# A block of attention, recurrence and FFN on eight cores: tiles of 416 and 256 tokens instead of three of 256, and one slot table instead of three

## The chip, the cores and the metric

The kernel runs on the 8 cores of one Trainium2 chip, with no traffic between them. Cores 0 to 3 work on the first batch element, 4 to 7 on the second; each core owns 512 of the 2048 tokens. Times are device microseconds of the slowest core. TensorE is called PE, VectorE DVE, ScalarE ACT, GpSimd POOL and SyncE SP here.

## The reference

```python
# x (2, 2048, 512); d = 512, 16 heads of 32, windows of 128
def cond(E, y, w):      # modulated, demodulated projection
    ys = y / sqrt(512)
    d = rsqrt(einsum('bi,io->bo', ys * ys, w * w) + 1e-8)
    return einsum('bsi,io->bso', E * ys[:, None, :], w) * d[:, None, :]

def attn(x, w_qkv, w_out):   # each block of 128 queries sees its own and the previous block of keys
    q, k, v = split(x @ w_qkv)                 # 16 heads x 32
    s = q @ concat(k_prev, k_own).T / sqrt(32) # query i: keys i+1 .. i+128 of the 256
    return concat_heads(softmax(mask(s)) @ concat(v_prev, v_own)) @ w_out

def rnn(x, h0, Wx, Wh, b):   # over the 2048 tokens
    xp = x @ Wx + b
    h[t] = tanh(xp[t] + h[t-1] @ Wh)
    return h

x = x + attn(cond(x, cond_1024, w_cond), w_qkv, w_out)
x = x + relu(rnn(x, cond_1024) @ W1 + b1) @ W2 + b2
```

## The kernel before

A core computes its 512 own tokens (four blocks of 128 queries) and what these need of the tokens ahead of them. The recurrence is run in parallel pieces, each warmed up over 32 tokens (`WARM`), so x after attention is also needed for the 32 tokens before the core's own; these 32 are the halo queries, in the block ahead of the first own one. Their keys reach one block further back.

fp32 products are made of rounded fp32r parts: a number is split into hi (rounded by ACT) and lo (the rest, by DVE), and a product is three matmuls, hi·hi, hi·lo and lo·hi (`three`, L1168). Every result that goes on into a product is thus read from PSUM twice: by ACT (hi) and then by DVE (lo); only then its buffer is free. There are two such work buffers in PSUM (`work_bank`), used in turn.

**Items.** A tile is 256 tokens (two blocks; `NT` = 3 tiles, 768 tokens). Its items are xT (x transposed and scaled, `turn`, L1174), cT (conditioned x, transposed), k, q, v, then out (the product with w_out), x1T (x plus attention, transposed) and xp (its product with W_x). xT, cT, k, q, xp and x1T come as two halves of the feature chunks (xT0, xT1), v and out by block. A half of cT, k, q or xp is 24 matmuls of 256 columns (`product`, L1182; its first chunk's own loop, L1193 to L1198, waits for the first half of the operand, then the second), a v or out item 12 matmuls of 512 columns (`rows`; L1234 to L1238 for out).

**Units.** A unit of attention is one block of 128 queries and four heads: scores (12 matmuls, L1285), select and maximum (DVE, `max_of`, L912 to L914), exp (ACT, four instructions, L702), reciprocal of the sums (DVE, L919), scaling of the probabilities (POOL, L551), their transposes (PE, L1295), two masks into SBUF (DVE, `mask`, L928 and L930), and the product with v (PE, 16 matmuls, L1312). The first tile has the units of its second block alone, all 128 queries of it, though only 32 of them are used later. That makes 5 blocks x 4 = 20 units.

**Slots.** What stands in a slot is written by hand in three tables (`FIRST`, `MID`, `ENDING`), one for each tile. In slot s, PE issues scores of unit s, the transposes of unit s - 4 (`LAG_T`) and the product with v of unit s - 5 (`LAG_V`), then the slot's items. DVE does the maximum, rests of xT and x1T, the reciprocal of unit s - 1, the masks of unit s - 4, and then the other rests. ACT does oT and the items that come soon (xT, x1T, xp), the exp, then the other roundings. Each table has five slots after its last unit, so that all units of a tile are through before the next tile's begin. ENDING has no next tile to prepare.

**Ahead of the slots.** SP loads x and the weights; POOL squares w_cond (L540) and PE sums the squares (L1264) for the demodulation; then cT, k, q and v of the first tile run on PE. Weights are split into hi and lo whole, w_cond and w_qkv by ACT and DVE, w_out and w_x by ACT and POOL (L545). Behind the slots come the scan (35 steps, L1361 and L1366) and the FFN (L1170 to L1172 again), which the change leaves as they are.

## Time and profile before

| | us |
|---|---|
| median of three runs | 433.4 (430.98 to 433.47) |
| profiled execution, time | 433.54 |
| its span, slowest core (6) | 431.7 |
| start and sums of squares | 0 to 15.7 |
| cT, k, q, v of the first tile | 15.7 to 39.8 |
| slots of the first tile (`FIRST`) | 39.8 to 76.8 |
| slots of the second (`MID`) | 76.8 to 132.5 |
| slots of the last (`ENDING`), to the last scores, and after | 132.5 to 159.9, to 194.4 |
| scan | 194.4 to 333.6 |
| FFN | 333.6 to 431.7 |

The stages follow one another on PE, so their lengths add up to the span; the bounds are the first instructions of a stage in the timeline. The eight cores do the same work, with spans from 422.9 to 431.7 us.
### The profile page before, as it was taken

The page shows a single profiled execution, that of the slowest core. Times are in us where ns is not written, and L with a number is a line of the kernel's source. Part 1 is how long each engine was busy: PE and PEld are TensorE (multiplying, and loading weights), DVE is VectorE, ACT ScalarE, POOL GpSimd, SP SyncE. Part 2 cuts the span into 40 slices and gives each one's busy share as a digit, 9 for nine tenths or more (in the row PEclk, how much of TensorE's full clock was granted, in tenths as well). Part 3 has the DMA queues.
Part 4 walks back from the last instruction along what each step waited for, and adds up shares of the span by engine and source line. Part 5 has one row for each costly group of instructions (what it writes and reads, how often), then busy time and mean ns, then how long its engine had stood idle before and what let it go on. Part 6 is the DMA issues. An engine that isn't in the chain of part 4 may idle for free.

```text
span 431.7 us, 7602 instructions; the slowest of 8 cores (422.9 to 431.7 us)
## 1 busy us (share of the span) xinstructions
PE 401.4 (93%) x2970; PEld 356.8 (83%) x2970; DVE 256.8 (59%) x748; ACT 185.4 (43%) x576; POOL 47.7 (11%) x43
## 2 busy tenths in 40 slices
PE   2999899999998988779999999999999999999993
PEld 2698788788876975579999999999999888888872
DVE  2754554587643574425888888888888862233321
ACT  4455522275313553125566555655666522222120
POOL 4204510032100225000000000000000140000000
PEclk9999999999999995888999999999999999999998
DMA  6963000000001930006500000000000100000002
GB/s 181 309 138 106 3 2 2 0 2 2 2 2 36 323 131 0 2 0 202 192 0 2 2 0 2 2 0 2 2 1 2 26 0 0 2 0 2 0 1 103
DMA packets 11466, 19.19 MB, mean 44 GB/s; under 512 B 3936, under 2 KB 3936, under 8 KB 10912
## 3 DMA queue, kind: packets, MB, share of 16 engines
q1 hardware_dynamic: 10816, 18.38, 13.7%
q8 instruction: 25, 0.41, 0.4%
q0 software_dynamic: 80, 0.26, 0.4%
q14 instruction: 17, 0.14, 0.1%
q10 hardware_dynamic: 528, 0.00, 0.1%
HBM read 17.59 MB, written 1.05 MB: 43 GB/s over the span
## 4 chain that ended last, share of the span: by engine, by line
PE 85%; DVE 5%; ACT 4%; issue 2%; DMA 2%; POOL 0%; SPq 0%; DVEq 0%; ACTq 0%
PE ps L1361 23%; PE ps L1170 13%; PE ps L1172 12%; PE ps L1171 12%; PE ps L1366 8%; PE ps L1285 2%; PE ps L1295 2%; PE ps L1312 2%; ACT probs L702 2%; DMA stage_probs<-w_cond 2%; PE ps L1264 2%; PE ps L1234 2%; PE ps L1235 1%; PE ps L1348 1%; PE ps L1238 1%
## 5 line engine op out<-in xcount | busy, mean ns | idle before, releaser
L1361 PE MATMUL ps<-states,w_h_hi 128*128 128x276 f32 (+1 forms) x560 | 136.1, 339 | 1.6 <-DVE states L982 1.6
L1366 PE MATMUL ps<-states,w_h_lo 128*128 128x138 f32 (+1 forms) x526 | 119.9, 228 | 0.0
L1361 PEld LDWEIGHTS ps<-states,w_h_hi 128*128 128x128 f32 x560 | 103.9, 190 | 2.0 <-issue 1.3
L1366 PEld LDWEIGHTS ps<-states,w_h_lo 128*128 128x128 f32 x526 | 101.7, 193 | 0.0
L725 ACT ACTIVATE states<-pre 128x138 fp32r<-128x138 f32 (+1 forms) x140 | 44.7, 319 | 56.8 <-DVE pre L975 49.6
L982 DVE TENSOR_TENSOR states<-pre,states 128x138 fp32r<-128x138 f32 (+1 forms) x144 | 42.9, 298 | 10.9 <-ACT pre L728 10.4
L969 DVE TENSOR_TENSOR pre<-ps,xp 128x138 f32<-128x138 f32 (+1 forms) x140 | 38.7, 297 | 12.4 <-PE ps L1366 12.2
L743 ACT ACTIVATE hid_tmp<-ps,b_T 128x512 f32<-128x512 f32 x16 | 18.8, 1176 | 57.4 <-PE ps L1172 57.4
L728 ACT ACTIVATE pre<-pre 128x138 f32<-128x138 f32 (+1 forms) x140 | 42.2, 302 | 0.0
L975 DVE TENSOR_TENSOR pre<-pre,ps 128x138 f32<-128x138 f32 (+1 forms) x140 | 40.9, 292 | 1.2
L702 ACT ACTIVATE probs<-ps,neg_max 128x128 f32<-128x128 f32 x80 | 28.3, 372 | 29.1 <-DVE neg_max L914 29.0
L1071 DVE CAST hid_hi<-hid_tmp 128x512 fp32r<-128x512 f32 x16 | 6.8, 426 | 47.4 <-ACT hid_tmp L743 47.4
L551 POOL TENSOR_TENSOR probs<-probs,row_inv 128x512 f32<-128x512 f32 x20 | 20.8, 1041 | 97.3 <-DVE row_inv L919 97.3
L1170 PE MATMUL ps<-states,w_hi_sb 128*128 128x512 f32 (+2 forms) x68 | 26.6, 391 | 0.0
L1172 PE MATMUL ps<-states,w_lo_sb 128*128 128x512 f32 (+2 forms) x68 | 26.3, 387 | 0.0
L1171 PE MATMUL ps<-states,w_hi_sb 128*128 128x512 f32 (+2 forms) x68 | 26.3, 386 | 0.0
L1170 PE MATMUL ps<-w_hi_sb,hid_hi 128*128 128x512 f32 x64 | 25.3, 395 | 0.0
L1171 PE MATMUL ps<-w_lo_sb,hid_hi 128*128 128x512 f32 x64 | 25.1, 392 | 0.0
L1172 PE MATMUL ps<-w_hi_sb,hid_lo 128*128 128x512 f32 x64 | 25.0, 390 | 0.0
L1170 PE MATMUL ps<-cT_hi,w_qkv_hi 128*128 128x256 f32 x84 | 24.6, 293 | 0.0
L1171 PE MATMUL ps<-cT_lo,w_qkv_hi 128*128 128x256 f32 x84 | 23.8, 283 | 0.0
L1172 PE MATMUL ps<-cT_hi,w_qkv_lo 128*128 128x256 f32 x84 | 23.8, 283 | 0.0
(167 smaller groups left out, 803.9 us busy)
## 6 DMA issues: line engine op xcount, KB each, us to landing
w_raw<-w SPq DMA_DIRECT2D x8, 1024.0 KB, 13.4
x_nat<-xseq SPq DMA_DIRECT2D x3, 512.0 KB, 10.5
stage_probs<-w_cond SPq DMA_DIRECT2D x4, 256.0 KB, 7.4
stage_own<-w_qkv SPq DMA_DIRECT2D x1, 1024.0 KB, 9.7
stage_q<-w_qkv SPq DMA_DIRECT2D x1, 1024.0 KB, 11.8
stage_v<-w_qkv SPq DMA_DIRECT2D x1, 1024.0 KB, 14.0
stage_probs<-w_out SPq DMA_DIRECT2D x8, 128.0 KB, 4.1
stage_own<-w_x SPq DMA_DIRECT2D x1, 1024.0 KB, 7.1
```

What stands on the lines that cost most here:

```text
L551: nc.gpsimd.tensor_tensor(probs[U % 4][:, :, :], probs[U % 4][:, :, :], row_inv[:, U % 4, :].unsqueeze(2).to_broadcast([P, GH, P]), ALU.mu ...
L702: last = nc.scalar.activation(probs[u % 4][:, r, :], scores_of(n % 2, u)[1][:, r, :], ACT.Exp, bias=neg_max[:, u % 4, r:r + 1], scale=SCAL ...
L725: rounded = nc.scalar.activation(states[:, state_slot(s + 1), m, 0, cols], pre[:, m, cols], ACT.Tanh)
L728: nc.scalar.activation(pre[:, m, cols], pre[:, m, cols], ACT.Tanh).then_inc(t_done, 1)
L969: nc.vector.tensor_tensor(pre[:, m, columns(s)], step_bank[s % 2][m][:, 0, columns(s)], xp_of(s, columns(s))[:, m, :], ALU.add).then_inc(h ...
L975: nc.vector.tensor_tensor(pre[:, m, columns(s)], pre[:, m, columns(s)], step_bank[s % 2][m][:, 1, columns(s)], ALU.add).then_inc(pre_ready, 1)
L982: nc.vector.tensor_tensor(now[:, 1, :], pre[:, m, cols], now[:, 0, :].bitcast(F32), ALU.subtract)\
L1170: nc.tensor.matmul(dst, a[0], b[0], start=first, stop=False, tile_position=at)
L1171: nc.tensor.matmul(dst, a[0], b[1], start=False, stop=False, tile_position=at)
L1172: return nc.tensor.matmul(dst, a[1], b[0], start=False, stop=last, tile_position=at)
L1361: nc.tensor.matmul(sums[m][:, :, cols], w_h_hi[:, k, m * P:(m + 1) * P], now[:, k, :, cols], start=(taken[m] == 0 and not lo_was_first), s ...
L1366: last = nc.tensor.matmul(sums[m][:, 0, cols], w_h_lo_sb[:, k, m * P:(m + 1) * P], now[:, k, 0, cols], start=False, stop=(taken[m] == DC))
```

## The change

- x is loaded as 160 + 256 + 256 tokens (the 32 halo queries and the block ahead of them, then the own 512). The first 416 are one wide tile: xT, cT and k come in four items (xTA0 to xTA3, one for each chunk of 128 features), of 416 columns. q and xp leave out the block ahead: 288 columns. The second tile, of 256 tokens, has items as before (xTB0, xTB1, ...). The second block of x is loaded from ACT's DMA queue.
- The halo queries of all 16 heads are one unit: POOL lays out copies of q (`q_apart`), one head's rows kept in each 32 columns and zeros elsewhere, so that 12 matmuls of the whole array (128 rows, 160 key columns) make all scores; 32 matmuls of 32 columns make the product with v. The unit stands fifth, after the four of block 1. There are 17 units.
- One table (`MAIN`, 23 rows) takes the place of three. PE issues in a slot the transposes, the product with v, and only then the scores; DVE the masks first. oT and out stand in the slot in which the block's last product with v is issued, or next to it.
- w_qkv's parts and w_out are split in pieces of 512 columns, between the items of the first tile; w_out's lo moves from POOL to DVE, w_x's stays on POOL, once, ahead of the copies of q.
- POOL sets more constants at the start (masks for the halo unit, zeros in cT's pad and in oT).

The three places at which instructions change order. First PE, in the slot that makes the first half of k for the second own tile (k0 before, kB0 now). Scores are L1285 before and L1354 now, transposes L1295 and L1364, the product with v L1312 and L1383; before:

```order
L1285 MATMUL ps<-kT_hi,qT_hi 128x256 x2
L1285 MATMUL ps<-kT_lo,qT_hi 128x256 x2
L1285 MATMUL ps<-kT_hi,qT_lo 128x256 x2
L1285 MATMUL ps<-kT_hi,qT_hi 128x256 x2
L1285 MATMUL ps<-kT_lo,qT_hi 128x256 x2
L1285 MATMUL ps<-kT_hi,qT_lo 128x256 x2
L1295 MATMUL ps<-ident,probs_74 128x128 x4
L1312 MATMUL ps<-prev_T_71,v_nat 32x128 x4
L1312 MATMUL ps<-own_T_69,v_nat 32x128 x4
L1193 MATMUL ps<-cT_hi,w_qkv_hi 128x256
L1194 MATMUL ps<-cT_hi,w_qkv_lo 128x256
```

and now:

```order
L1364 MATMUL ps<-ident,probs_77 128x128 x4
L1383 MATMUL ps<-prev_T_74,v_nat 32x128 x4
L1383 MATMUL ps<-own_T_72,v_nat 32x128 x4
L1354 MATMUL ps<-kT_hi,qT_hi 128x256 x2
L1354 MATMUL ps<-kT_lo,qT_hi 128x256 x2
L1354 MATMUL ps<-kT_hi,qT_lo 128x256 x2
L1354 MATMUL ps<-kT_hi,qT_hi 128x256 x2
L1354 MATMUL ps<-kT_lo,qT_hi 128x256 x2
L1354 MATMUL ps<-kT_hi,qT_lo 128x256 x2
L1227 MATMUL ps<-cT_hi,w_qkv_hi 128x256
L1228 MATMUL ps<-cT_hi,w_qkv_lo 128x256
```

The scores moved behind the transposes and the product with v; what follows at once is the item. Then DVE in the same slot: L912 to L914 are the select, the maximum and its scaling (now L953 to L955), L919 the reciprocal, L928 and L930 the masks (now L979 and L980), L846 the rest of k. Before:

```order
L912 COPY_PREDICATED ps<-own_pred,ps 128x4x128
L913 TENSOR_REDUCE row_max<-ps 128x4
L914 TENSOR_SCALAR neg_max<-row_max 128x4
L919 RECIPROCAL row_inv<-row_sum 128x4
L928 TENSOR_TENSOR own_T_68<-ps,own_mask 128x512
L930 TENSOR_TENSOR prev_T_70<-ps,prev_mask 128x512
L846 TENSOR_TENSOR kT_lo<-ps,kT_hi 128x2x256
```

and now:

```order
L979 TENSOR_TENSOR own_T_71<-ps,own_mask 128x512
L980 TENSOR_TENSOR prev_T_73<-ps,prev_mask 128x512
L953 COPY_PREDICATED ps<-own_pred,ps 128x4x128
L954 TENSOR_REDUCE row_max<-ps 128x4
L955 TENSOR_SCALAR neg_max<-row_max 128x4
L960 RECIPROCAL row_inv<-row_sum 128x4
L880 TENSOR_TENSOR kT_lo<-ps,kT_hi 128x2x256
```

The masks of an older unit moved ahead of the select and maximum of this slot's. Last PE behind the last scores. Before, three units drain and the next item is out (L1234):

```order
L1285 MATMUL ps<-kT_hi,qT_lo 128x256 x2
L1295 MATMUL ps<-ident,probs_75 128x128 x4
L1312 MATMUL ps<-prev_T_70,v_nat 32x128 x4
L1312 MATMUL ps<-own_T_68,v_nat 32x128 x4
L1295 MATMUL ps<-ident,probs_72 128x128 x4
L1312 MATMUL ps<-prev_T_71,v_nat 32x128 x4
L1312 MATMUL ps<-own_T_69,v_nat 32x128 x4
L1295 MATMUL ps<-ident,probs_73 128x128 x4
L1312 MATMUL ps<-prev_T_70,v_nat 32x128 x4
L1312 MATMUL ps<-own_T_68,v_nat 32x128 x4
L1234 MATMUL ps<-w_out_hi,oT_hi 128x512
```

and now items of xp (L1227 and L1228, four pairs, then L1232; later L1217 to L1219) stand between the last units:

```order
L1354 MATMUL ps<-kT_hi,qT_lo 128x256 x2
L1227 MATMUL ps<-x1T_A_hi,w_x_hi 128x288
L1228 MATMUL ps<-x1T_A_hi,w_x_lo 128x288
L1227 MATMUL ps<-x1T_A_hi,w_x_hi 128x288
L1228 MATMUL ps<-x1T_A_hi,w_x_lo 128x288
L1227 MATMUL ps<-x1T_A_hi,w_x_hi 128x288
L1228 MATMUL ps<-x1T_A_hi,w_x_lo 128x288
L1227 MATMUL ps<-x1T_A_hi,w_x_hi 128x288
L1228 MATMUL ps<-x1T_A_hi,w_x_lo 128x288
L1232 MATMUL ps<-x1T_A_lo,w_x_hi 128x288 x4
L1364 MATMUL ps<-ident,probs_76 128x128 x4
L1383 MATMUL ps<-prev_T_73,v_nat 32x128 x4
```

Two of xp's four wide items moved between the last units' transposes and products.

The diff, cut:

```diff
+    HALO = WIN + WARM
+    WIDE = HALO + TT
+    PAD = 2 * TT - WIDE
+    XPW_A = WARM + TT
+    BLOCKS = 1 + OB
+    UNITS = 1 + OB * DC
...
-            sp.dma_start(x_nat[0][:, :, :], x_tiles[0]).then_inc(x_in[0], 16)
+            sp.dma_start(x_nat[0][:, 1, :], x_tiles[0][:, 1, :]).then_inc(x_in[0], 16)
+            sp.dma_start(x_nat[0][P - WARM:P, 0, :], x_tiles[0][P - WARM:P, 0, :]).then_inc(x_in[0], 16)
...
-        BY_VECTOR = 4
+        BY_VECTOR = 5
         WEIGHTS = len(parts)
+        PIECES_AFTER = {(1, 0): ((1, 0), (1, 1)), (1, 1): ((1, 2), (1, 3)), (1, 2): ((2, 0), (2, 1)),
+                        (1, 3): ((2, 2), (2, 3)), (2, 0): ((3, 0), (3, 1)), (2, 1): ((3, 2), (3, 3)),
+                        (3, 0): ((4, 0),), (3, 1): ((4, 1),), (3, 2): ((4, 2),), (3, 3): ((4, 3),)}
...
-        W_H_SLOT = 8
-        MID = [["v1_", "x1T0", "x1T1"], [], ["xp0", "xT0"], ["xp1", "xT1"], ["cT0"], ["cT1"], ["k0"], ["k1"],
-               ["oT0", "q0"], [], ["q1"], ["out0"], ["oT1", "v0", "out1"]]
-        FIRST = [["xT0", "xT1"], ["cT0"], ["cT1"], ["k0"], ["k1"], ["q0"], [], ["q1"], ["oT1", "v0", "out1"]]
-        ENDING = [["v1_", "x1T0", "x1T1"], [], ["xp0"], [], [], ["xp1"], [], [],
-                  ["oT0"], ["out0"], ["x1T0_"], [], ["oT1", "out1"], ["x1T1_"], ["xp0_", "xp1_"]]
-        BEFORE = [["xT0", "xT1"], ["cT0", "cT1"], ["k0", "k1"], ["q0", "q1"], ["v0", "v1"]]
+        W_H_SLOT = 17
+        BEFORE = [["xTA0", "xTA1", "xTA2", "xTA3"], ["cTA0", "cTA1", "cTA2", "cTA3"], ["kA0", "kA1", "kA2", "kA3"],
+                  ["qA0", "qA1", "qA2", "qA3"], ["v1"]]
+        MAIN = [["v2"], ["v0"], ["v3"], ["xTB0", "xTB1"], ["cTB0"], ["cTB1"], ["kB0"], ["qB0"], ["oT1", "kB1", "out1"],
+                ["oT0", "qB1"], ["out0"], ["x1T1", "v4"], ["x1T0"], ["oT2", "v5"], ["out2"], ["x1T2"], ["xpA0"],
+                ["oT3", "xpA1"], ["out3"], ["x1T3"], ["xpA2"], ["oT4", "xpA3", "out4"], ["x1T4", "xpB0", "xpB1"]]
+        BLOCK_ORDER = (1, 0, 2, 3, 4)
+        UNIT_LIST = [(j, w) for j in BLOCK_ORDER for w in (range(DC) if j > 0 else (0,))]
...
+            rest_of_part(BY_VECTOR)
+            gp.wait_ge(setup_gps, SET_HALO)
+            emptied(gp, "qA2")
+            emptied(gp, "qA3")
+            for x in range(2):
+                nc.gpsimd.tensor_tensor(
+                    q_apart[x][:, :, :].rearrange("p r (g q) -> p r g q", g=DC),
+                    qT[x][:, :, 0:WARM].bitcast(F32).unsqueeze(2).to_broadcast([P, DC, DC, WARM]),
+                    q_mask[:, :].rearrange("p (g q) -> p g q", g=DC).unsqueeze(1).to_broadcast([P, DC, DC, WARM]),
+                    ALU.mult).then_inc(q_set_apart, 1)
...
+            act.dma_start(x_nat[1][:, :, :], x_tiles[1]).then_inc(x_in[1], 16)
...
-            for n, plan in enumerate(plans):
-                for s in range(len(plan.slots)):
-                    row = plan.slots[s]
-                    if plan.unit(s) is not None:
-                        max_of(n, plan.unit(s))
-                    for item in row:
-                        if item.kind in TURNS and not item.name.endswith("_"):
-                            lo_part(plan, item)
-                    if plan.unit(s - 1) is not None:
-                        invert(n, plan.unit(s - 1))
-                    if plan.unit(s - LAG_T) is not None:
-                        mask(n, plan.unit(s - LAG_T))
-                    for item in row:
-                        if item.kind not in TURNS or item.name.endswith("_"):
-                            lo_part(plan, item)
+            for s, row in enumerate(rows):
+                if 0 <= s - LAG_T < UNITS:
+                    mask(s - LAG_T)
+                if s < UNITS:
+                    max_of(s)
+                for item in row:
+                    if item.kind in TURNS:
+                        lo_part(item)
+                if 0 <= s - 1 < UNITS:
+                    invert(s - 1)
+                for item in row:
+                    if item.kind not in TURNS:
+                        lo_part(item)
...
+            def scores(U):
+                j, w = UNIT_LIST[U]
+                pe.wait_ge(exp_done, CREDIT + U - 1)
+                if j == 0:
+                    pe.wait_ge(q_set_apart, 2)
+                    for r in range(DC):
+                        last = three(scores_of(U)[0][:, r, PAD:2 * P], [t[:, r, :] for t in q_apart],
+                                     [t[:, r, PAD:2 * P] for t in kT], True, True)
+                    last.then_inc(scores_done, 1)
+                    return
...
+                sides = ((prev_T, j % 4, True), (own_T, (j + 1) % 4, False))
+                for slot in range(DC) if j == 0 else (w,):
+                    for probs_T, s, first in sides:
+                        for h, (r, g) in enumerate(heads_of(slot)):
+                            cols = slice(r * P + g * HEAD, r * P + (g + 1) * HEAD)
+                            o_tokens = slice(P - WARM, P) if j == 0 else slice(0, P)
+                            moving = probs_T[U % 2][:, r, g * WARM:(g + 1) * WARM] if j == 0 else probs_T[U % 2][:, h, :]
+                            last = nc.tensor.matmul(o_bank[h * HEAD:(h + 1) * HEAD, slot, o_tokens], v_nat[:, s, cols],
+                                                    moving, start=first, stop=not first, tile_position=(0, h * HEAD))
                 last.then_inc(pv_done, 1)
...
-            for n, plan in enumerate(plans):
-                for s, row in enumerate(plan.slots):
-                    for lag, stage in ((0, scores), (LAG_T, turn_probs), (LAG_V, probs_v)):
-                        if plan.unit(s - lag) is not None:
-                            stage(n, plan.unit(s - lag))
-                    for item in row:
-                        if item.kind == "oT":
-                            continue
-                        if item.kind == "out":
-                            if n == 0:
-                                pe.wait_ge(w_lo_late, WEIGHTS - BY_VECTOR)
-                        emit(plan, item, (1,) if half_ahead(n, item.name) else (0, 1))
-                    for item in sum(plan.slots[s + 1:s + 2], []):
-                        if half_ahead(n, item.name):
-                            emit(plan, item, (0,))
+            for s, row in enumerate(rows):
+                for lag, stage in ((LAG_T, turn_probs), (LAG_V, probs_v), (0, scores)):
+                    if 0 <= s - lag < UNITS:
+                        stage(s - lag)
+                for item in row:
+                    if item.kind != "oT":
+                        emit(item)
```

## Rows read from the trace of the kernel before

**Rows 1.** The page's first line.

```profile
span 431.7 us, 7602 instructions; the slowest of 8 cores (422.9 to 431.7 us)
...
```

**Rows 2.** Windows, core 6: stretch, length, busy by engine, PEclk, DMA share, GB/s.

```profile
...
0.00:15.70 15.70, 8.04 (x16) 4.10 (x17) 6.51 (x11) 6.75 (x11) 7.13 (x17) 1.00 0.78 232
15.70:39.80 24.10, 23.65 (x170) 21.88 (x168) 13.30 (x19) 11.94 (x16) 2.83 (x1) 1.00 0.64 177
39.80:76.80 37.00, 33.88 (x307) 29.45 (x308) 18.76 (x38) 14.70 (x48) 10.53 (x6) 1.00 0.01 2
76.80:132.50 55.70, 54.16 (x514) 46.36 (x512) 35.13 (x70) 21.56 (x86) 8.33 (x8) 1.00 0.01 1
132.50:159.90 27.40, 25.86 (x257) 22.51 (x256) 15.92 (x35) 13.08 (x58) 5.44 (x6) 1.00 0.58 193
159.90:194.40 34.50, 26.52 (x196) 20.67 (x197) 13.78 (x30) 9.07 (x26) 7.43 (x4) 0.75 0.00 0
...
```

**Rows 3.** Chain of waits, a middle slot: start, length, engine, tile, line, count.

```profile
...
107.52 0.91 PE ps L1285 x12
108.43 0.59 PE ps L1295 x4
109.02 0.57 PE ps L1312 x16
...
```

**Rows 4.** Chain of waits in the last stretch before the scan.

```profile
...
183.62 0.70 DVE x_nat L827
...
185.86 0.36 PE ps L1193
...
```

**Rows 5.** Timeline of PE: start, length, engine, line, operation, tiles, shapes.

```profile
...
26.00 0.28 PE L1170 MATMUL ps<-cT_hi,w_qkv_hi 128*128 128x256 f32 x1
26.12 0.28 PE L1171 MATMUL ps<-cT_lo,w_qkv_hi 128*128 128x256 f32 x1
...
36.12 0.39 PE L1172 MATMUL ps<-w_qkv_hi,cT_lo 128*128 128x512 f32 x1
36.35 0.39 PE L1170 MATMUL ps<-w_qkv_hi,cT_hi 128*128 128x512 f32 x1
...
40.75 1.10 PE L1178 MATMUL ps<-ident,x_nat 128*128 128x128 f32 x8
...
250.70 0.34 PE L1361 MATMUL ps<-states,w_h_hi 128*128 128x276 f32 x1
...
250.94 0.34 PE L1361 MATMUL ps<-states,w_h_hi 128*128 128x276 f32 x1
...
```

**Rows 6.** Timeline of PE at the start.

```profile
...
9.60 6.68 PE L1264 MATMUL ps<-w_sq,ys_rows 128*128 128x512 f32 x8 [1.47 <-POOL w_sq L540]
...
15.71 0.68 PE L1193 MATMUL ps<-xT_hi,w_cond_hi 128*128 128x256 f32 x1
...
```

**Rows 7.** Windows of core 1, then of core 6, 165 to 170 us.

```profile
...
165.00:170.00 5.00, 4.99 (x52) 3.70 (x51) 2.52 (x5) 1.16 (x1) 3.77 (x1) 1.00 0.00 0
...
165.00:170.00 5.00, 4.54 (x40) 3.07 (x33) 3.08 (x5) 2.40 (x2) 1.83 (x2) 0.50 0.00 0
...
```

**Rows 8.** Groups by line to 196 us: count, busy us, mean ns, idle before.

```profile
...
L702 ACT ACTIVATE probs<-ps,neg_max 128x128 f32<-128x128 f32 x80 | 28.3, 372 | 29.1 <-DVE neg_max L914 29.0
...
L913 DVE TENSOR_REDUCE row_max<-ps 128x4 f32<-128x512 f32 x20 | 13.8, 692 | 0.7
...
L928 DVE TENSOR_TENSOR own_T<-ps,own_mask 128x512 f32<-128x512 f32 x20 | 13.5, 673 | 2.6 <-PE ps L1295 2.6
...
L545 POOL TENSOR_TENSOR w_x_lo<-stage_own,w_x_hi 128x2048 fp32r<-128x2048 f32 x1 | 4.6, 4611 | 0.9 <-ACT w_x_hi L596 0.9
...
L846 DVE TENSOR_TENSOR kT_lo<-ps,kT_hi 128x512 fp32r<-128x512 f32 x6 | 4.1, 691 | 6.9 <-ACT kT_hi L628 6.9
...
L628 ACT ACTIVATE kT_hi<-ps 128x512 fp32r<-128x512 f32 x6 | 3.6, 599 | 6.1 <-PE ps L1172 6.1
...
```

More of the change, by code:

```diff
@@ L60, in __init__, with __getitem__ @@
                     item.split, split = split, split + 1
[L61 to L73 removed]
+    def __getitem__(self, name):
+        return self.items[name]
 def block_kernel(nc, xseq, cond, firsts, signs, w_cond, w_qkv, w_out, w_x, w_h, b_h, w1, b1, w2, b2, out):
@@ L658, in _ @@
             act.wait_ge(ys_set, 1)
-            for i, row in enumerate(before.slots):
+            for i, row in enumerate(before_rows):
                 if i == 1:
@@ L864, in _ @@
             dve.wait_ge(setup_gps, SET_ALL)
-            for item in before.slots[0]:
-                lo_part(before, item)
+            for item in before_rows[0]:
+                lo_part(item)
             for k in range(DC):
@@ L1175, in turn, with chunks @@
+            def chunks(bank, item, weight, col, src, tokens, waits):
+                if item.wide:
+                    return product(bank[:, 0:tokens.stop - tokens.start], weight, col + item.w * P, src, tokens,
+                                   waits if item.w == 0 else None)
                 for j in range(2):
-                    for q in range(BLK):
-                        c = 2 * w + j
-                        last = nc.tensor.transpose(bank[:, j * TT + q * P:j * TT + (q + 1) * P],
-                                                   src[:, q, c * P:(c + 1) * P], ident[:, :])
```

582 lines of the change are left out of this document (301 added, 281 removed).

## The prediction

> **What bounds the kernel now.** I read the page's span first, then busy time by stretch, then the chain of waits, then single instructions. The profiled execution ran 433.54 us, with a span of 431.7 us on its slowest core [rows 1]; the median of the three runs is 433.4, so a sum made against this execution is a sum against the median to within 0.2 us.
>
> The table by stretch [rows 2] covers the first 194.4 us; the scan and the FFN behind it are not touched. TensorE (PE) is the busy engine in every row after the first: 23.65 of 24.10, 33.88 of 37.00, 54.16 of 55.70, 25.86 of 27.40. Only the row from 159.9 to 194.4 stands apart: 26.52 of 34.50 at a mean granted clock of 0.75. In the chain of waits [rows 3] a middle slot goes from PE to PE: scores 0.91, turning 0.59, product with v 0.57. A unit of attention thus costs 0.91 + 0.59 + 0.57 = **2.07 us** of PE. In the last stretch [rows 4] the chain leaves PE: add the residual, turn, round, and only then the last projection (183.62 to 185.86, 2.2 us with PE nearly empty).
>
> A record's length is not PE's cost, since records overlap. What counts is the distance of starts [rows 5]: 0.12 us between 256-column matmuls (26.00, 26.12), 0.23 between 512-column ones (36.12, 36.35; 0.228 over the stretch), that is 0.45 ns a column, and (0.228 - 0.12) / 256 = 0.42 ns for each further one. So 416 columns cost 0.12 + 160 x 0.42 = 0.187 and 288 columns 0.134. A 24-matmul item (half of k of a 256-token tile) costs 24 x 0.12 = 2.88; a v or out item 12 x 0.228 = 2.74; four transposes 0.52 (eight take 1.10 with the tail of the last record [rows 5]).
>
> **PE work, part by part.** *cT and k* run on 768 tokens now, 6 items each, 17.3 us; after on 416 + 256: 48 x 0.187 + 48 x 0.12 = 14.7. Two kinds: -5.1. *q and xp* go from 768 to 288 + 256 tokens: 48 x 0.134 + 5.76 = 12.2 each, -10.2. *Units*: 20 x 2.07 = 41.4 become 16 x 2.07 = 33.1 and one halo unit. That has 12 full-array score matmuls of 160 columns. The nearest rows are the scan's: a 276-column and a 138-column matmul, each with weights of its own, start 0.24 us apart as a pair [rows 5], against 0.42 x 414 = 0.17 by columns; so 0.12 for a matmul with its own weights is what I take, and by columns alone 0.07 is the low bound: 12 x 0.12 = 1.44 (0.8). Its turning is 0.59, and its matmuls with v are four times those of a unit (0.57) with a quarter of the columns each: 0.57 by columns, 2.3 by count, and as short ones bring new weights every time I take 2.3. Together 4.3 (low bound 2.0), so the units come to 37.4, -4.0. *x1T* loses four transposes, -0.5. v, out and xT keep their counts. Sum 146.9 - 19.9 = 127.0.
>
> The Trainium skill (TensorE: Matmul & The Clock Gate, section Back-to-back issue gap) gives N/2.4 + 2.5 ns per matmul; by it 160 columns take 69 ns, the halo unit's scores 0.83, and the sum is 0.6 us smaller. The scan's pair above speaks for the larger figure where every matmul brings new weights.
>
> **Start and first tile (to the first scores, now at 39.8).** Before cT stand the sums of w_cond squared, which start as w_cond lands and hold PE from 9.60 to the first cT matmul at 15.71 [rows 6]. The change loads 0.83 MB of x ahead of or beside w_cond instead of 0.52. At 232 GB/s [rows 2] 0.31 MB is 1.3 us: **+1.3**. Bounds: the second x tile now leaves from ACT's queue, so SP's own first x load is shorter by 0.2 MB, which would be -0.6 if queues did not share; the two further transposing items, 1.04, and their slower freeing of two buffers make +1.7. The Trainium skill (DMA: Bandwidth & Descriptors, section Issuing engines are not separate DMA queues) says that DMAs of several issuing engines interleave on the same 16 engines; by it the move to ACT's queue saves issue time only, and the sum stays at +1.3 rather than -0.6. Then cT, k, q of 416, 416 and 288 columns and one v: 8.97 + 8.97 + 6.43 + 2.74 = 27.1 against 22.8, with the same 1.4 us of waits: +4.3. First scores at 45.4, **+5.6**.
>
> **From first scores to scan.** Now 39.8 to 194.4 = 154.6 us, of which PE work by the costs above is 123.1 and waits 31.5. Of these 17.1 lie after 159.9, where the last four units drain without other work to lie beside them (17.4 us of work in 34.5), and 14.4 before, at the starts of tiles: the pipeline of four to five slots (scores, exp, turn, v) is emptied at each tile and filled again. After, one table of 23 rows holds all 17 units; out, x1T and xp of a block stand a few slots behind its units, so the end has work of xp beside it. PE work is 127.0 - 27.1 - 2.1 (xT of the wide tile, before) = 97.9, **-25.2**.
>
> Waits after, walked slot by slot: the first half of k waits for cT's second item (1.85), out of block 1 for the low part of its oT (1.2), xp's first chunk for x1T of block 2 (0.7), the last out to x1T to xp (1.6; now 2.2 for the same step [rows 4]): 5.3. On top 5% of the work for small gaps, 4.9: the even stretch before, 107.5 to 132.5, needs 24.95 us for 24.1 of work (3.5%). Start of the scan, 1.1. Low clock: core 6 holds 0.50 from 165 to 170 us where core 1 holds 1.00 [rows 7]; a low us costs up to half of itself. The drain shrinks but remains, so I keep 3. Sum 97.9 + 5.3 + 4.9 + 1.1 + 3 = 112.2, that is **-42.4**.
>
> **What is hidden, and by what.** DVE's slot [rows 8]: mask now ahead (2 x 0.67), then select and maximum at 0.69 each and a short one (1.6 together), then ACT's exp (4 x 0.37), the rounding of the item (0.60) and its rest (0.69). Before, the chain from scores to a free buffer is 1.6 + 1.5 + 0.6 + 0.7 = 4.4 with mask beside exp; after it is 1.35 longer, 5.75, against 2.07 + 2.88 = 4.95 of PE. PE may run a slot ahead, since turning needs the mask of the slot before, and the later slots with v or out items have one rounding or none, in which DVE makes it up; I count nothing for it and price it as a rival. On POOL, the low part of w_x (4.6 us [rows 8]) and two copies of q stand ahead of the first normalisation, whose unit is turned only four slots (some 14 us) later; if that cover went, it would cost some 3 us once. The memsets lie in POOL's empty time. w_out's low part moves to DVE (4 x 1.1) into the first tile, where DVE is busy 13.3 of 24.1 [rows 2]. W_h and W1 load from the last v item on, some 30 us before the scan, as now. The third x tile, read only from slot 3, has over 25 us to land.
>
> **Sum.** +5.6 - 42.4 = -36.8, the scan and the FFN at 0: 433.5 - 36.8 = **397 us**. About half of it is work, half is waits.
>
> **Rivals.**
> 1. *DVE and ACT pace slots 4 to 7 and 9.* Five slots at 5.75 instead of 4.95 are 4.0; the three slots with 2.6 to 2.8 of PE work are held at some 3.4 by the mask, 2. Time 403. For it: mask first is on the chain from scores to exp; against: DVE was busy 35 of 55.7 in the middle [rows 2].
> 2. *Waits stay.* The stalls come from the pair of work buffers and the lag of a unit, not from tile ends, and the 31.5 us come back: 433.5 + 5.6 - 25.2 = 414. For it: the 14.4 us before 159.9 lie partly within tiles. Against: 107.5 to 132.5 runs almost without waits.
> 3. *Better.* The continuous table keeps PE busy and neither the 4.9 nor the 3 is there: 389. For it: core 1 holds 1.00 in the drain where core 6 has 0.50 [rows 7].
> 4. *Slower.* PE is granted the low level after the gaps at 0 to 45 us or in the v slots and holds it through the table, as core 6 does at 165 us. Each us of the table at the low level costs up to 0.5, so the gain is gone from 74 us of low level on, and with the whole 97.9 us of work and the first tile at half clock the time is near 490. Against: every stretch of this stage up to 159.9 has 1.00 [rows 2], with gaps of up to a microsecond or two in it.
> 5. *The change does not do what it says*: the order of PE shows the units in one run and the items between them, so only a weight that comes late could undo it; some 420.
>
> **How the numbers follow.** Forecast (391 to 401) 0.52, rival 1 (401 to 407) 0.18, rival 2 (407 to 418) 0.11, rival 3 (383 to 391) 0.14, rival 4 0.03, rival 5 0.02. The range 386 to 412 holds the first two, half of the second and most of the third; the bounds of the unknown costs (start -1.9 to +0.4, halo unit -2.3) stay within it. A measurement of this kernel tells about 1% from no change, so faster means below 429 and slower above 438: 0.95, 0.02 and 0.03.
>
> **What would show it.** Right: first scores near 45 us; scan start near 158; span after scan start unchanged; slots of 4.95 us around the k and q items, PE's busy share over 95% in the table. Wrong: idle of PE before L1354 released by ACT's exp (rival 1); a run of a granted clock of 0.50 outside the last 15 us (rival 4); idle before the L1227 matmuls put down to split parts in most slots (rival 2); first scores past 48 us (the start is dearer).

## The result, and the profile after

The changed kernel takes **391.0 us** (median of 389.97 to 403.4, four runs) against 432.9 of the kernel before: ratio 0.9032, 95% interval 0.899 to 0.9073. Forecast were 397 and 386 to 412, so the time is inside the range and 6 us under the point. The 403.4 is a run in which the cores of one die were slowed; ratios leave such runs out, here and below. The profiled execution ran 391.26 us. The first line of its page, and its row of the granted clock in 40 slices:

```profile
span 389.5 us, 6989 instructions; the slowest of 8 cores (384.7 to 389.5 us)
...
PEclk9999999999999998899999999999999999999997
...
```

Ahead of the end the clock falls in slices 16 and 17 alone (146 to 166 us), with an 8 in each; before, it fell in slices 16 to 19 (162 to 205 us), with a 5 first. Core 2 is the slowest core now, and its windows by stage answer to [rows 2]; the columns are the same (PE, PEld, DVE, ACT and POOL busy, then PEclk, DMA share, GB/s). The bounds are the first cT matmul (17.5), the first scores (45.3), slots 4 and 9 (61.5 and 91.7), the end of the last slot with scores (124.4) and the first matmul of the scan (151.3):

```profile
...
0.00:17.50 17.50, 8.71 (x23) 5.16 (x24) 6.04 (x11) 7.79 (x11) 9.91 (x30) 1.00 0.86 259
17.50:45.30 27.80, 27.80 (x158) 26.55 (x156) 18.87 (x36) 13.91 (x27) 0.79 (x2) 1.00 0.47 115
45.30:61.50 16.20, 14.92 (x105) 11.73 (x104) 12.47 (x18) 9.95 (x33) 9.13 (x5) 1.00 0.01 2
61.50:91.70 30.20, 28.50 (x337) 24.68 (x335) 20.05 (x45) 12.43 (x56) 6.24 (x6) 1.00 0.01 1
91.70:124.40 32.70, 32.70 (x338) 26.80 (x335) 26.20 (x55) 14.33 (x64) 7.28 (x7) 1.00 0.29 83
124.40:151.30 26.90, 23.19 (x212) 19.28 (x210) 10.90 (x25) 11.29 (x27) 6.65 (x3) 1.00 0.29 97
151.30:162.00 10.70, 10.12 (x57) 9.99 (x57) 4.98 (x21) 4.41 (x17) 0.00 (x0) 0.68 0.74 216
...
```

Three things stand in it. Ahead of the scores, from 17.5 to 45.3 PE has no idle time at all; [rows 2] had 0.45 us. From 91.7 to 124.4 it has none either. And after the last scores there are 26.9 us up to the scan where before there were 34.5, at a clock of 1.00 instead of 0.75.

PE's waits between the first scores and the scan's start, by the line that waits and what ended the wait (total, times, longest):

```profile
...
PE ps L1423 <- DVE states L1029: 1.6, 2, 1.1
PE ps L1354 <- ACT probs L737: 1.1, 1, 1.1
PE ps L1227 <- ACT cT_hi L670: 0.9, 1, 0.9
PE ps L1300 <- DVE x_nat L866: 0.9, 1, 0.9
PE ps L1227 <- ACT x1T_B_hi L675: 0.8, 1, 0.8
PE ps L1296 <- DVE oT_lo L874: 0.5, 1, 0.5
...
```

With two of 0.5 and two of 0.2 they sum to 7.2 us, 0.5 of it behind the scan's first matmul. Before, the same list began with 4.0 us of turning that waits for the masks.

Set against the steps of the forecast, slowest core against slowest core:

| | before, core 6 | after, core 2 | difference | forecast |
|---|---|---|---|---|
| first cT matmul | 15.71 | 17.53 | +1.8 | +1.3 |
| first scores | 39.84 | 45.31 | +5.5 | +5.6 |
| first scores to scan | 154.6 | 106.0 | -48.5 | -42.4 |
| scan to end of span | 237.3 | 238.2 | +0.9 | 0 |
| span | 431.7 | 389.5 | -42.2 | -36.8 |

Between first scores and scan six of the eight cores take 106.04 to 106.10 us; the other two, cores 4 and 7, take 107.5 and are granted 0.89 from 137 to 152 us. Before, cores 1, 2 and 5 took 149.7 to 149.9 and the others 151.0 to 156.4. So of the 48.5 us of the slowest core some 43.7 are the kernel's, and 4.9 are what core 6 lost in the old drain beyond the fastest cores, at a clock of 0.75.

### The profile page after: what moved, and what is told of

Same layout as the page of the kernel before. It is cut to its first block, busy times and chain, and to the rows that moved or that the text cites. A ratio compares the mean times of both kernels' runs of the same rounds, so it can differ in the third digit from the quotient of the medians.

```text
span 389.5 us, 6989 instructions; the slowest of 8 cores (384.7 to 389.5 us)
## 1 busy us (share of the span) xinstructions
PE 366.6 (94%) x2678; PEld 327.5 (84%) x2678; DVE 247.5 (64%) x734; ACT 178.0 (46%) x552; POOL 45.6 (12%) x56
## 4 chain that ended last, share of the span: by engine, by line
PE 83%; DVE 6%; ACT 4%; issue 3%; DMA 2%; ACTq 0%; DVEq 0%
PE ps L1423 25%; PE ps L1217 12%; PE ps L1219 11%; PE ps L1218 11%; PE ps L1428 9%; PE ps L1354 3%; ACT probs L737 2%; DMA x_nat<-xseq 2%; PE ps L1383 2%; PE ps L1410 2%; PE ps L1318 1%; PE ps L1296 1%; PE ps L1292 1%; DVE row_max L954 1%; PE ps L1364 1%
## 5 line engine op out<-in xcount | busy, mean ns | idle before, releaser
L764 ACT ACTIVATE pre<-pre 128x138 f32<-128x138 f32 (+1 forms) x140 | 42.2, 302 | 0.0
L737 ACT ACTIVATE probs<-ps,neg_max 128x128 f32<-128x128 f32 x68 | 24.0, 365 | 34.7 <-DVE neg_max L955 29.9
L1118 DVE CAST hid_hi<-hid_tmp 128x512 fp32r<-128x512 f32 x16 | 8.7, 543 | 47.8 <-ACT hid_tmp L779 47.8
L1217 PE MATMUL ps<-states,w_hi_sb 128*128 128x512 f32 (+2 forms) x68 | 26.6, 391 | 0.0
L1219 PE MATMUL ps<-states,w_lo_sb 128*128 128x512 f32 (+2 forms) x68 | 26.3, 387 | 0.0
L1217 PE MATMUL ps<-w_hi_sb,hid_hi 128*128 128x512 f32 x64 | 25.3, 395 | 0.0
L1219 PE MATMUL ps<-w_hi_sb,hid_lo 128*128 128x512 f32 x64 | 25.0, 390 | 0.0
L596 POOL TENSOR_TENSOR probs<-probs,row_inv 128x512 f32<-128x512 f32 x17 | 17.7, 1040 | 55.5 <-DVE row_inv L960 55.5
L1217 PE MATMUL ps<-cT_hi,w_qkv_hi 128*128 128x256 f32 (+2 forms) x56 | 17.1, 306 | 0.0
L1218 PE MATMUL ps<-cT_lo,w_qkv_hi 128*128 128x256 f32 (+2 forms) x56 | 16.8, 300 | 0.0
## 6 DMA issues: line engine op xcount, KB each, us to landing
w_raw<-w SPq DMA_DIRECT2D x8, 1024.0 KB, 14.1
```

The source lines that it names most:

```text
L737: last = nc.scalar.activation(probs[U % 4][:, r, :], scores_of(U)[1][:, r, :], ACT.Exp, bias=neg_max[:, U % 4, r:r + 1], scale=SCALE, accu ...
L764: nc.scalar.activation(pre[:, m, cols], pre[:, m, cols], ACT.Tanh).then_inc(t_done, 1)
L1217: nc.tensor.matmul(dst, a[0], b[0], start=first, stop=False, tile_position=at)
L1218: nc.tensor.matmul(dst, a[0], b[1], start=False, stop=False, tile_position=at)
L1219: return nc.tensor.matmul(dst, a[1], b[0], start=False, stop=last, tile_position=at)
```

## The experiments

Twelve kernels ran. Since the time of a run hangs on the slowest core's start and clock, the length from the first scores to the scan (106.1 us in the changed kernel, within 0.1 us on every core without a low clock there) is given beside it. It shows smaller differences than the time does.

**The order inside a slot, DVE's half undone.** In the slot loop of DVE:

```diff
-                if 0 <= s - LAG_T < UNITS:
-                    mask(s - LAG_T)
                 if s < UNITS:
                     max_of(s)
 ...
                     invert(s - 1)
+                if 0 <= s - LAG_T < UNITS:
+                    mask(s - LAG_T)
```

> The changed kernel with DVE's masks put back behind the maximum and the reciprocal in every slot (as before the change); nothing else differs. Theory A: in slots 4 to 8 the pace is a ring over DVE and ACT, masks 1.35, select and maximum 1.6, exp 1.4, rounding 0.6, rest 0.7, 5.9 us a slot in the trace against 4.95 of PE work. With the masks beside the exp the ring is 4.5, PE paces at 4.95, and some 4.5 us come back; in the six short slots (2.5 to 2.8 us of PE work) the masks now stand behind the maximum in the way of the next product with v, +0.3 to +0.8 each. Net 387 to 391 against 391.0. Theory B: the 5.9 us come from PE and POOL (turning waits for the normalisation), the order on DVE is free: 391, long slots stay at 5.9.

Measured: 407.9 us (0.9391 of before, 0.9325 to 0.9457), 122.5 to 125.1 us from first scores to scan. Both theories miss. The chain of waits of the slowest core through slot 12, which holds a unit and x1T0 alone (start, length, engine, tile, line, count; L1367 is turning, L1386 the product with v, L1357 the scores, L953 and L954 select and maximum), and PE's largest wait:

```profile
...
106.92 0.63 PE ps L1367 x4
107.54 0.58 PE ps L1386 x16
108.12 0.93 PE ps L1357 x10
...
109.18 0.71 DVE ps L953
109.91 0.70 DVE row_max L954
...
111.08 0.57 DVE own_T L979
111.66 0.61 DVE prev_T L980
...
112.40 0.90 PE ps L1367 x4
...
PE ps L1367 <- DVE prev_T L980: 10.1, 7, 3.2
...
```

From one turning (106.92) to the next (112.40) the chain goes turning, product with v, scores, select, maximum, a rest and the reciprocal, masks, turning. With PE's new order and DVE's old one the slot is a closed ring of 5.3 us or more, whatever items it holds. Behind the three slots with no item but x1T0, x1T2 or x1T3, at most 2.6 us of PE work, turning waits 2.79, 3.19 and 2.70; its other four waits, behind fuller slots, are 0.64 or less. The short slots had been priced at +0.3 to +0.8. The waits for the masks are 10.1 of the 19 us lost in this stage. In the half-empty stretch the clock falls too, 0.90 from 92 to 126 us and 0.79 from 126 to 167; what each has of the rest no run parts.

**Masks late in the long slots only** (4 to 9):

```diff
+                late = 4 <= s <= 9
-                if 0 <= s - LAG_T < UNITS:
+                if 0 <= s - LAG_T < UNITS and not late:
                     mask(s - LAG_T)
 ...
                     invert(s - 1)
+                if 0 <= s - LAG_T < UNITS and late:
+                    mask(s - LAG_T)
```

> The changed kernel with DVE's masks behind the maximum and the reciprocal in slots 4 to 9 only, first elsewhere. Theory A: the 4.5 us of the ring come back and the short slots keep what they have: 386 to 388. Theory B: 391, no change.

Measured: 391.4 us (0.9011, 0.8944 to 0.9078); 105.7 us from first scores to scan. The ring of DVE and ACT that rival 1 named is there in the changed kernel. Its chain of waits through one slot with a cT item:

```profile
...
68.66 0.47 DVE cT_lo L891
69.13 0.60 DVE own_T L979
69.73 0.60 DVE prev_T L980
70.33 0.61 DVE ps L953
70.96 0.70 DVE row_max L954
72.16 1.24 ACT probs L737 x7
73.40 0.74 ACT cT_hi L670 x2
...
```

Rest of cT, two masks, select, maximum, exp, rounding, and again the rest at 74.56: 5.9 us, near the row sum of the forecast (5.75). With late masks the maxima of slots 4 to 8 stand 5.25 to 5.30 apart (core 1) in place of 5.47 to 5.91, and that of slot 8 starts 2.8 us sooner against slot 0. But only 0.4 us are left at the scan, not the 4.5 of theory A. Slot 8 holds 7.7 us of PE work, and it takes up part of what the ring leaves late: from its maximum to the next are 7.9 us here and 6.1 in the changed kernel. And this run is not free of a ring: in slots 4 and 5 late masks close the one of the run before, 5.28 us from turning (65.89) to turning (71.17). The 0.4 is thus what one ring costs more than the other. The price of rival 1's ring is read below, where both halves are undone and neither ring stands in these slots: 1.6 us.

**PE's half undone:**

```diff
-                for lag, stage in ((LAG_T, turn_probs), (LAG_V, probs_v), (0, scores)):
+                for lag, stage in ((0, scores), (LAG_T, turn_probs), (LAG_V, probs_v)):
```

> The changed kernel with PE's order in a slot as before (scores, turning, product with v); DVE as in the changed kernel. Theory A: in the long slots PE waits for a work buffer behind all three, so their order changes nothing there; in the short ones scores no longer wait for the mask of an older unit, while turning and with it DVE's leading mask come 0.9 us later: 389 to 394. Theory B (the order on PE carries part of the gain): 396 or more.

Measured: 393.3 us (a single run, no interval); 107.6 us from first scores to scan on six cores, +1.5; the other two take 109.1. It lies in theory A's range.

**Both halves undone** (the two diffs together):

> The changed kernel with both orders inside a slot as before the change: PE scores, turning, product with v; DVE maximum, reciprocal, masks. So the tiles, the halo unit and the one table are tried without the new order. Theory A (work and drains carry the gain, and the new order is worth little more than the 0.5 to 2.8 us seen with one half of it undone in long slots or on PE): 390 to 395. Theory B (the order carries a third of the gain, as the 407.9 with late masks alone would suggest): 402 to 408. With late masks alone each slot was a closed ring of 5.3 us (turning, product with v, scores, select, maximum, masks, turning); with scores ahead of turning the ring is open, which speaks for A.

Measured: 398.1 us (0.9191, 0.9172 to 0.9209), between the two theories. From first scores to scan 112.3 to 114.4. PE's largest wait, and the windows that answer to the fifth and sixth above:

```profile
...
PE ps L1364 <- DVE prev_T L980: 6.7, 4, 2.7
...
91.70:126.00 34.30, 31.29 (x312) 24.08 (x311) 24.50 (x54) 14.07 (x64) 7.48 (x8) 1.00 0.33 98
126.00:160.00 34.00, 27.00 (x228) 22.41 (x226) 11.48 (x26) 12.68 (x32) 6.46 (x3) 0.95 0.17 58
...
```

The long slots are fuller than the changed kernel's: PE is idle for 0.2 us from 61.5 to 91.7, against 1.7. The first matmul of out0 (slot 10), here and then in the changed kernel's core 2:

```profile
...
96.47 0.50 PE L1292 MATMUL ps<-w_out_hi,oT_hi 128*128 128x512 f32 x1
...
97.57 0.50 PE L1292 MATMUL ps<-w_out_hi,oT_hi 128*128 128x512 f32 x1
...
```

Counted from first scores (45.77 and 45.31) that is 50.7 against 52.3: up to there the new order costs 1.6 us, the two waits of 0.9 (k's first half for cT) and 0.5 (out1 for the low part of oT). Some 8.3 us are lost behind it, in the short slots and the drain, where turning waits for masks that stand behind the maximum. So the new order is worth **7 us net: it costs 1.6 in the long slots and saves 8.3 behind them**.

**The new order alone, in the kernel before:** the same two edits turned round, in its three tables.

> The kernel before with only the order inside a slot changed: PE turning, product with v, scores; DVE's masks first. Tiles, units and tables as before. Theory A: the eleven slots with an item of cT, k or q get the ring of 5.9 us in place of 4.95: up to +10, while short slots and drains win up to 5: 434 to 442 against 432.9. Theory B: the order is a gain by itself: 425 to 430.

Measured: 439.4 us (1.0108, 1.0034 to 1.0182), some 1% slower. The sum fits theory A, its place only in part. The trace of the slowest core (5) has this at the start of the first tile, DVE, POOL and then PE's largest wait; the last two rows are DVE and POOL on core 0:

```profile
...
41.97 4.51 DVE L914 TENSOR_SCALAR neg_max<-row_max 128x4 f32<-128x4 f32 x1
...
41.96 4.50 POOL L545 TENSOR_TENSOR w_x_lo<-stage_own,w_x_hi 128x2048 fp32r<-128x2048 f32 x1 [0.88 <-ACT w_x_hi L596]
...
PE ps L1193 <- DVE xT_lo L853: 5.0, 1, 5.0
...
41.63 0.17 DVE L914 TENSOR_SCALAR neg_max<-row_max 128x4 f32<-128x4 f32 x1
...
41.64 4.60 POOL L545 TENSOR_TENSOR w_x_lo<-stage_own,w_x_hi 128x2048 fp32r<-128x2048 f32 x1 [0.87 <-ACT w_x_hi L596]
...
```

A scaling of 128 x 4 numbers, 0.17 us elsewhere, lasts 4.51, and ends when POOL's 4.50 us instruction does; PE then waits 5.0 for xT. Counted from first scores, the second tile's first maximum comes at 44.2 instead of 39.4: 4.7 us. Only cores 1 and 5 have this hold. There DVE's first scaling starts 0.01 us behind POOL's instruction; on the six others it starts no later, and takes 0.17. Cores 1 and 5 are the slowest of the eight, so the time has the hold in it.

Cores 0, 3 and 6, without the hold, take 153.5 us from first scores to scan, 3.7 more than the fastest three of the kernel before. In the second tile their maxima stand 5.5 to 5.9 apart where those of the kernel before stand 4.6 to 4.7, and its out0 comes 85.6 us behind first scores instead of 83.5. So theory A's ring is there and costs some 2 us, not 10; the rest comes in the last tile, with a clock of 0.90 from 160 to 195 us. The larger loss is an accident of the start that the new order brought about.

**The same hold in the changed kernel.** DVE's first scaling, POOL's low part of w_x, and the first exp on ACT:

```profile
...
49.13 3.40 DVE L955 TENSOR_SCALAR neg_max<-row_max 128x4 f32<-128x4 f32 x1
...
47.90 4.60 POOL L579 TENSOR_TENSOR w_x_lo<-stage_own,w_x_hi 128x2048 fp32r<-128x2048 f32 x1 [28.89 <-ACT w_x_hi L642]
...
52.62 0.37 ACT L737 ACTIVATE probs<-ps,neg_max 128x128 f32<-128x128 f32 x1 [4.80 <-issue]
...
```

POOL's instruction ends at 52.50, DVE's held one at 52.53, and the exp starts at 52.62. In pieces:

```diff
-                nc.gpsimd.tensor_tensor(parts[i][2][1], parts[i][0], parts[i][2][0].bitcast(F32),
-                                        ALU.subtract).then_inc(w_lo_late, 1)
+                for k in range(DC):
+                    last = nc.gpsimd.tensor_tensor(parts[i][2][1][:, k, :], parts[i][0][:, k, :],
+                                                   parts[i][2][0][:, k, :].bitcast(F32), ALU.subtract)
+                last.then_inc(w_lo_late, 1)
```

> The changed kernel with POOL's low part of w_x in four instructions of 512 columns in place of one of 2048. In the trace DVE's small scaling of the first maximum, 0.17 us elsewhere, takes 3.40 and ends at 52.53, POOL's 4.6 us instruction at 52.50. Theory A: POOL's instruction holds DVE's back; in pieces of 1.15 the wait is a third, the first exp starts 2 us or more earlier, and PE's 1.1 us wait at the third scores goes: 389.3 to 390.6. Theory B (chance, or the wait is for something else): 391, and the 3.4 us stay.

Measured: 388.3 and 388.7 us (two runs, no interval); 104.9 us from first scores to scan, -1.2, on all eight cores. The other half of the 2.5 us is outside this stage. POOL and DVE in that kernel:

```profile
...
46.97 5.04 POOL L580 TENSOR_TENSOR w_x_lo<-stage_own,w_x_hi 128x512 fp32r<-128x512 f32 x4 [28.88 <-ACT w_x_hi L644]
...
48.21 0.17 DVE L957 TENSOR_SCALAR neg_max<-row_max 128x4 f32<-128x4 f32 x1
...
```

The first scaling takes 0.17 again; it starts as the first piece, of 1.3 us, ends. The second, inside the last piece, starts at 51.61, takes 0.43, and ends with POOL's stretch. So a piece still holds DVE, but for its own rest only, and PE's wait at the third scores is gone from its list. Theory A in its mechanism; the time is under its 389.3. The Trainium skill (SBUF — State Buffer, section SBUF: two separate sides) has the rule: DVE, in a two-port mode or with two SBUF inputs, and GpSimd share a port pair, and whichever starts second is blocked until the other's whole instruction ends. The traces agree, with 3.40 and 4.51 us for an instruction of 0.17 and with the order of the starts on the eight cores above; that the scaling ran in such a mode is not shown by a trace.

**The drain filled or not.** The four wide xp items moved into the last slot:

```diff
-                ["xpA0"], ["oT3", "xpA1"], ["out3"], ["x1T3"], ["xpA2"], ["oT4", "xpA3", "out4"], ["x1T4", "xpB0", "xpB1"]]
+                [], ["oT3"], ["out3"], ["x1T3"], [], ["oT4", "out4"], ["x1T4", "xpA0", "xpA1", "xpA2", "xpA3", "xpB0", "xpB1"]]
```

> The changed kernel with the four wide xp items moved from slots 16 to 21 into the last slot; the same instructions otherwise. Theory A (the gain of waits is that items lie beside the drain of the last units): PE's work is the same, the drain of slots 16 to 21 runs without it, and 4 x 1.6 us stand at the end: 395 to 398, with a lower granted clock in the drain on some cores. Theory B (PE's work sets the time, wherever it stands): 390 to 392.

Measured: 0.9155 of before (0.9121 to 0.9189), some 396.6 us; 111.3 to 114.4 from first scores to scan. Windows of the slowest core in the drain:

```profile
...
120.00:125.00 5.00, 2.82 (x33) 1.86 (x32) 4.61 (x11) 3.05 (x17) 2.08 (x2) 0.73 1.01 298
125.00:130.00 5.00, 4.58 (x26) 3.32 (x26) 2.06 (x4) 2.27 (x2) 3.69 (x2) 0.50 0.72 246
...
```

PE's busy time and its granted clock are much like those of the old drain: 2.82 of 5 us, and behind it a clock of 0.50, as on core 6 in [rows 7]. What stands beside the last units is worth 5.6 us, work and clock together. Theory A.

**Columns on the path.** q of the wide tile on 416 columns instead of 288:

```diff
-                                  slice(PAD + WIDE - XPW_A, PAD + WIDE) if wide else slice(0, TT), None)
+                                  slice(PAD, PAD + WIDE) if wide else slice(0, TT), None)
```

> The changed kernel with q of the wide tile on all 416 columns in place of 288 (the 128 more are not used). Theory A: in the first tile PE's columns are the path, 4 items x 12 matmuls x 128 columns x 0.42 ns = 2.6 us: 393.3 to 393.9. Theory B (the splitting on ACT and DVE sets the pace of the q items): 391 to 391.5.

Measured: 393.4 us (0.9078, 0.906 to 0.9096), +2.4; from first scores to scan 106.1 as in the changed kernel, so the loss is ahead of the scores: from the first cT matmul to the first scores it is 30.4 us as a mean over the cores, against 27.7. Theory A: work removed in the first tile is time.

**The start.** x on one queue:

```diff
-            act.dma_start(x_nat[1][:, :, :], x_tiles[1]).then_inc(x_in[1], 16)
+            sp.dma_start(x_nat[1][:, :, :], x_tiles[1]).then_inc(x_in[1], 16)   # ahead of w_cond
```

> The changed kernel with the second block of x (512 KB) issued by SP, behind the first and ahead of w_cond, in place of ACT's queue. In the trace it lands at 8.70 from ACT's queue, beside w_cond, and the first cT matmul starts at 17.53. Theory A (the queues share the transfer engines, so a block that stands ahead of w_cond in one queue gets their whole rate): it lands at 6 to 7, the transposes and sums follow, the first cT matmul comes up to 1 us earlier: 390 to 391. Theory B (what was gained by the second queue is its issue time): it lands no earlier, w_cond later, and cT starts 0.4 to 1 us later: 391.4 to 392.

Measured: 391.4 us (0.9013, 0.8956 to 0.9071). The first transpose that needs the second block starts at 8.2 us as a mean over the eight cores, in both kernels, and the first cT matmul at 16.7 in both. Neither theory's shift is there; which queue issues the block makes no difference. Then the squares' sums and w_cond's splitting between the items of xT, with the pieces of w_x:

```diff
+            SUMS_AT = {"xTA2": (0,), "xTA3": (1,), "cTA0": (2, 3)}    # PE: sums ahead of these items
+        COND_AFTER = {0: (), 1: (0,), 2: (1,), 3: (2, 3)}            # ACT, DVE: chunks of w_cond behind these
```

> The changed kernel with the low part of w_x in four pieces, and at the start the sums of squares of w_cond's chunks (PE) and the splitting of w_cond (ACT, DVE) put between the four transposing items of x, in place of behind them. Theory A (in the start PE, ACT and DVE wait for one another's buffers while the other work, all there by 9.7 us, stands behind in order): the first cT matmul starts 1 to 2 us earlier than 17.53, and the pieces bring the 2.5 us of the run with pieces alone: 386.5 to 387.7. Theory B (the arrival of x and w_cond sets the start): 388.5, as with the pieces alone.

Measured: 390.8 us (0.9017, 0.8982 to 0.9052). The first cT matmul stands at 15.1 to 18.3 us over the cores, mean 16.9 against 16.7: theory A is wrong. Two cores, the first transposes that had to wait for x's second block, and the first cT matmul:

```profile
...
7.17 1.54 PE L1266 MATMUL ps<-ident,x_nat 128*128 128x128 f32 x6 [1.73 <-DMA x_nat<-xseq]
...
15.41 0.46 PE L1230 MATMUL ps<-xT_hi,w_cond_hi 128*128 128x416 f32 x1 [0.95 <-DVE w_cond_lo L910]
...
8.99 1.54 PE L1266 MATMUL ps<-ident,x_nat 128*128 128x128 f32 x6 [0.55 <-DMA x_nat<-xseq]
...
18.29 0.46 PE L1230 MATMUL ps<-xT_hi,w_cond_hi 128*128 128x416 f32 x1 [0.92 <-DVE w_cond_lo L910]
...
```

x is there at 7.2 or 9.0, and cT follows 8.2 or 9.3 later; in the changed kernel's core 2 it is 8.8. The mix shortens nothing, and what differs between cores is mostly the arrival: in the changed kernel cT follows 8.2 to 9.1 behind x on every core. Last, both together:

> The kernel with pieces and mixed start, and all of x from SP ahead of w_cond. Theory A of both: x lands earlier and the start is then bound by w_cond and POOL's squares: 386 to 387.5. If the queue is free of effect: as the mixed start alone, within 0.3.

Measured: 390.4 us (0.9000, 0.8955 to 0.9044), as the mixed start alone. What holds the 8 to 9 us between x and cT, four items through two buffers or the splitting of w_cond, was not settled. These two kernels hold the pieces of w_x and still measure 390 to 391, not 388.5: most of their cores have the 104.9 us or so between scores and scan, but three in each take 106.4, and the slowest one starts later or has the low clock at the scan.

**The two savings together**, pieces and late masks in slots 4 to 9:

> The changed kernel with w_x's low part in four pieces and the masks behind the maximum in slots 4 to 9. From the first scores to the scan the changed kernel takes 106.1 us, the one with the mixed masks 105.7, the one with pieces 104.9, the same on every core that was read. Theory A (the two savings are in different slots and add): 104.5 there, and a time of 389.4. Theory B (the start of the table gained by the pieces is taken up by the ring of slots 4 to 8): 104.9. The time itself is blurred by the start (the first cT matmul lies at 14.2 to 17.6 us by core) and by a stretch at 0.50 of the clock at the start of the scan on some cores, each worth more than this.

Measured: 0.8975 of before (0.8925 to 0.9025), 387.9 to 390.8 us; 104.5 us from first scores to scan on seven cores, 106.0 on the eighth. The two add, theory A. The time is some 2 us under the changed kernel's, but the intervals overlap: the trace shows the gain, the time does not yet.

## Why the prediction was right, and where it was not

The 391.0 lies on the border between the forecast's own bracket (391 to 401) and rival 3 (383 to 391). The kind of gain and its stages came as forecast; single terms did not, and two of the agreements are luck, as said below.

**The work removed: right.** PE's unit costs hold. 416-column matmuls start 0.19 us apart (0.187 forecast), and the experiment on q's columns gives 2.4 us in the time and 2.7 in the trace where 2.6 were worked out from 0.42 ns a column.

**The halo unit: a term mis-sized.** Its score matmuls, then in the chain of waits its product with v and the scores behind it:

```profile
...
60.81 0.27 PE L1218 MATMUL ps<-kT_lo,q_apart_hi 128*128 128x160 f32 x1
60.92 0.28 PE L1219 MATMUL ps<-kT_hi,q_apart_lo 128*128 128x160 f32 x1
...
91.05 0.69 PE ps L1383 x50
91.75 0.91 PE ps L1354 x12
...
```

0.11 us a score matmul (0.12 taken, from the scan's pairs) makes 1.3 us. The isolated gap that the prediction cites from the Trainium skill (TensorE: Matmul & The Clock Gate, section Back-to-back issue gap), 69 ns for 160 columns, is too low here. By the Trainium skill (TensorE: Matmul & The Clock Gate, section LDWEIGHTS (loading the stationary operand)) a load of 128 columns takes 128 / 1.2, 107 ns, and the 0.11 agrees with that. The product with v, forecast at 2.3 by the count of matmuls, takes 0.69 for all of its 64 records, which is near the 0.57 by columns. Its short matmuls, in four column groups, overlap. The term was 4.3, and 2.6 came (1.3, 0.6 of turning and 0.69): 1.7 us.

**The start: mis-sized.** +1.8 on the slowest core, over the upper bound of 1.7. The mean over eight cores is worse: first cT matmul 14.1 before, 16.7 after, +2.6. The two queues don't explain it, since one queue starts as late; what does stays open. That first scores came at +5.5 for 5.6 is luck: on this core the first tile had 27.8 us in place of 28.5, as most of its 1.4 us of waits are gone, and the two errors cancel. The mean over the cores is +6.3.

**First scores to scan: right in kind, 6.1 us short.** 106.05 against 112.2. Of the difference 1.7 is the halo unit, 3 the low clock, which was not before the scan on six cores, and 1.4 waits: 9.85 came (106.05 less 96.2 of work; PE's list of waits has 6.7 of it) where 5.3 + 4.9 + 1.1 had been allowed. The waits named one by one are not all the ones that came. The first half of k was to wait 1.85 for cT (0.9 came), out of block 1 for its oT 1.2 (0.5), xp for x1T of block 2 0.7 (none); and POOL's long instruction was put down as hidden, while it holds DVE at the table's start, 1.2 us by the experiment with pieces. The last chain, out to x1T to xp, was forecast at 1.6 and came with 0.9 and 0.8.

**The low clock: right in size, wrong in place.** Windows of core 2, then core 3, at the scan's start:

```profile
...
150.00:152.00 2.00, 0.91 (x8) 0.73 (x7) 0.94 (x8) 1.67 (x5) 0.00 (x0) 1.00 0.00 0
...
154.00:156.00 2.00, 2.00 (x11) 2.00 (x10) 0.24 (x1) 0.00 (x0) 0.00 (x0) 0.50 0.71 225
...
150.00:152.00 2.00, 0.91 (x6) 0.78 (x6) 0.98 (x8) 1.97 (x7) 0.00 (x0) 1.00 0.00 0
...
154.00:156.00 2.00, 2.00 (x18) 1.94 (x18) 1.88 (x9) 1.15 (x5) 0.00 (x0) 1.00 1.07 354
...
```

Both have the same half-empty stretch at 150 us (0.91 of 2), and one is granted 0.50 behind it and the other 1.00. From scan to end core 2 takes 238.2, core 3 235.2: 3.0 us, in a stage that was forecast as unchanged. That the size agrees with the 3 taken for the drain is luck, and why one core fell and the other did not is not shown.

**Rival 1**, DVE and ACT pacing slots 4 to 9, was right in its mechanism (5.5 to 5.9 us a slot) and wrong in its price of 6: it costs 1.6, by the run with both halves undone, as slot 8's work takes up a part. The sign that the prediction gave for it, PE idle before the scores until an exp, came once, with 1.1 us, and was POOL's hold. **Rival 2** is out: waits fell from 31.5 to 9.85. **Rival 3** came close, 389 against 391.0: neither the whole 4.9 nor, before the scan, the 3 were there. **Rival 4** needed 74 us at the low level; the changed kernel's slowest core has some 7 at the scan's start.

**Where the gain of 42 comes from.** Columns and units give 21.6 of PE's work, 19.9 forecast and 1.7 for the halo unit. The new order in a slot gives 7, and xp beside the drain 5.6, each by its undoing. The rest, some 8, is put down to the pipeline that is filled once in place of three times and to the low clock in the old drain, less the longer start; no run undid the one table by itself, so this part is not shown. These parts are not independent, as the order alone in the old tables costs some 5, so they need not add up.

## What to carry to other kernels

Two orders on two engines belong together. With turning ahead of the scores on PE and the masks behind the maximum on DVE, they closed a ring that every slot with less work has to wait for, and cost 17 us; the other mix cost 1.5. A ring that is longer than a slot's work need not cost its excess: look for the next slot with work to spare before pricing it. And a run that opens one ring may close another, so read its trace before taking its time as a price. Compare cores and stages, not only times: a stage that reads 106.05 us on six cores tells a change of 0.4 that the time of the slowest core hides, and a loss on the slowest core may be there on two cores of eight.
